# Score keys split by rows and turned by the fetching DMA, in a masked attention kernel

## The chip, the core and the metric

The kernel runs on one core of one Trainium2 chip. Its time is the device time of one execution in microseconds (us): 2068.12 us in the median of 3 runs (2068.08 to 2068.47). Five engines work side by side, each through its own list of instructions: TensorE (PE in the rows, with its weight loads as PEld), VectorE (DVE), ScalarE (ACT), GpSimd (POOL) and SyncE (SP), which here only issues DMA transfers. They wait for one another through semaphores.

## What is computed

The reference, cut to what matters (N = 8192 nodes, D = 256 features, H = 128):

```
Qn = x @ Wq.T / max(norm, 1e-4)          # rows normalised
Kn = x @ Wk.T / max(norm, 1e-4)
att = softmax(where(adj > 0, Kn @ Qn.T, -9e15), axis=1)
prop = att @ x                            # where a row of adj has an edge, else x
g = 0.5 * prop + 0.5 * x
out = layernorm(x + g)                    # no weights, eps 1e-5
```

adj is an 8192 x 8192 matrix of int32, 256 MB, and is read once. In Kn @ Qn.T a row of the output belongs to a key, so the kernel walks over blocks of keys and, for each, over all queries.

## The kernel before

The work is cut into 16 blocks of 512 keys. A block has 32 steps of two tiles, 256 queries, each. In a step TensorE makes the scores of 256 queries against the block's 512 keys (`scores`, lines 858 to 860), ScalarE takes the exponential (line 411), VectorE multiplies by the mask (588), ScalarE casts to a high half in float16 (406), VectorE makes the low half, the rest in float16 (594), and TensorE adds the products with x to the sums (878 to 880 in the first block; 920, 922 and 898 in later ones). The mask comes from adj: SyncE loads it in chunks (line 230, four transfers of 256 KB for two steps, two buffers `raw`), ScalarE packs it (400), and VectorE transposes it in small squares (579).

A score is a product of two float32 numbers, each of which is kept as a high and a low float16 half: queries in `qh` and `ql` for all N, keys in `kk`, which has room for two blocks. The halves are made during the first block, beside its own work, in 32 halves of 256 rows, numbered h (two halves h are one block of keys). In step n of the first block, for the half that is due:

- TensorE projects half n+5 (line 832; into one PSUM bank, so it waits on `normed` for the bank's last user). ScalarE squares it (379), VectorE sums the squares and clamps (554, 556), GpSimd takes the power -1/2 (332), and VectorE multiplies (563, `normalise`). The rows of the half lie on the partitions then, in `qkn(h)`.
- At the end of step n TensorE turns half n+4 (line 845): four 128 x 128 transposes, two of queries and two of keys, into PSUM.
- ScalarE casts the turned queries and the turned keys to their high halves (384, 388), and VectorE takes the low halves (571, 573). For the first two blocks, h < 4, the keys go straight to `kk`. For later ones they go to `k_split`, a buffer for one block with a twin, and SyncE stores them in DRAM (265, `k_store`), one transfer of 256 KB for a block.
- GpSimd and ScalarE split x too (339, 393, 346).

The order is written out by hand, engine by engine, in the loops over n. The order of TensorE in a step is: scores(n), the products of step n-2 for one half of the features, project(n+5), the products for the other half, transpose(n+4).

In blocks 1 to 14 SyncE fetches the halves of the next block's keys in the middle of the block (line 287, `load_k`): a plain copy of 256 KB from DRAM to `kk`, 14 times in all. It stands in SyncE's list between two loads of adj. TensorE waits for it (`k_next`) at the start of the block that uses it.

Of the kernel before, what the change touches and what calls it, by code (L numbers as in the profile page):

```python
# [9 lines left out]

def adjacency_attention(nc, x, x_t, adj, w_t_q, w_t_k, out):


# [19 lines left out]
    H = w_t_q.shape[1]  # L33
    P = 128
# [21 lines left out]
    E_OUT = 29  # L56
    AHEAD = 5
    XT = 4
    EB = 4
# [10 lines left out]
                              r=QUADS, b=BLOCKS, c=LANES, t=TB, q=QUADS, x=CHUNKS, w=CW)  # L70
    k_store = nc.dram_tensor("k_split", (BLOCKS, P, 2 * ROWS), FP16, kind="Internal").ap()

    ctx = ExitStack()
    with ctx:
# [54 lines left out]
        xt_4 = y[:, 2:4, :]  # L129
        k_split = [acc_s[:, 2 + u, :].bitcast(FP16) for u in range(2)]  # L130

# [26 lines left out]

        def k_place(h):
            b = h // 2  # L160
            return kk[:, b, :] if b < 2 else k_split[b % 2]

# [5 lines left out]
        rn_ready, normed, transposed = sem("rn_ready"), sem("normed"), sem("transposed")  # L168
        split_hi, split_lo = sem("split_hi"), sem("split_lo")
        x_diff, x_hi, x_lo = sem("x_diff"), sem("x_hi"), sem("x_lo")  # L170
        k_stored = [sem("k_stored0"), sem("k_stored1")]
# [50 lines left out]
        def _(sp):  # L222
# [32 lines left out]
            for n in range(STEPS):  # L255
                h = n + 8
                if h < STEPS:
                    sp.wait_ge(projected, h - XT + 1)
                    load_xt(h)
                if n % 2 == 1:  # L260
                    b = n // 2 + 1
                    if 2 <= b < BLOCKS:

                        sp.wait_ge(split_lo, 2 * b + 2)
                        sp.dma_start(k_store[b], k_split[b % 2]).then_inc(k_stored[b % 2], 16)
                    b = n // 2 + 2
                    if b < BLOCKS:
                        sp.wait_ge(x_lo, 2 * (b - 2) + 2)
                        load_x(xs[b % 2], b, xs_loaded[b % 2])
                if n % CHUNK_STEPS == CHUNK_STEPS - 1 and n < STEPS - 1:  # L270
                    c = (n + 1) // CHUNK_STEPS + 2
                    sp.wait_ge(adj_packed, CHUNK_STEPS * (c - 1))
                    load_adj(c // CHUNKS, c % CHUNKS, c % 2)
# [10 lines left out]
            def load_k(nxt):  # L284

                sp.wait_ge(scores_ready, STEPS * (nxt - 1))
                sp.dma_start(kk[:, bass.ds(nxt % 2, 1), :].rearrange("p a n -> p (a n)"), k_store[nxt])\
                  .then_inc(k_next, 16)
# [86 lines left out]
        def _(act):  # L375
# [5 lines left out]
            def split(h):  # L381
                b, u = h // 2, h // 2 % 2
                act.wait_ge(transposed, h + 1)
                nc.scalar.copy(qh[:, HK * h:HK * (h + 1)], qk_t(h)[:, 0:HK]).then_inc(split_hi, 1)
                if b >= 4:
                    act.wait_ge(k_stored[u], 16 * (b // 2 - 1))
                at = HK * (h % 2)
                nc.scalar.copy(k_place(h)[:, at:at + HK], qk_t(h)[:, HK:2 * HK]).then_inc(split_hi, 1)

# [91 lines left out]
            for n in range(STEPS):  # L481
# [13 lines left out]
                if n + AHEAD < STEPS:  # L495
                    square(n + AHEAD)
                x_high(n)
                if n == 1:
# [52 lines left out]
        def _(dve):  # L551
# [7 lines left out]
            def normalise(h):  # L559
                dve.wait_ge(rn_ready, h + 1)  # L560

                wait(dve, transposed, {1: 0, 2: 1, 3: 2, 4: 3}.get(h, h))
                nc.vector.tensor_tensor(qkn(h).rearrange("p (a h) -> p a h", h=H),
                                        qk_p(h).rearrange("p (a h) -> p a h", h=H),
                                        rn[:, h % 2].unsqueeze(2).to_broadcast([P, TB, H]), ALU.mult).then_inc(normed, 1)

            def split(h):
                at = HK * (h % 2)

                dve.wait_ge(split_hi, 2 * h + 2)  # L570
                nc.vector.tensor_tensor(ql[:, HK * h:HK * (h + 1)], qk_t(h)[:, 0:HK], qh[:, HK * h:HK * (h + 1)],
                                        ALU.subtract)
                nc.vector.tensor_tensor(k_place(h)[:, ROWS + at:ROWS + at + HK], qk_t(h)[:, HK:2 * HK],  # L573
                                        k_place(h)[:, at:at + HK], ALU.subtract).then_inc(split_lo, 1)

# [126 lines left out]
            for n in range(STEPS):  # L702
# [8 lines left out]
                if n + AHEAD < STEPS:  # L711
                    sum_squares(n + AHEAD)
                if n % CHUNK_STEPS == CHUNK_STEPS - 1:
                    transpose_mask(n_c + CHUNK_STEPS, n // CHUNK_STEPS % 2 ^ 1)
# [100 lines left out]
        def _(pe):  # L815
# [20 lines left out]
            def transpose(h):  # L836
# [3 lines left out]
                if h >= 2:  # L840

                    pe.wait_ge(split_lo, h - 1 if h <= 4 else h)
                for a in range(2):
                    for j in range(STEP):
                        last = nc.tensor.transpose(qk_t(h)[:, HK * a + P * j:HK * a + P * (j + 1)],
                                                   qkn(h)[:, (2 * j + a) * H:(2 * j + a + 1) * H], ident[:])
# [229 lines left out]
```

## Time and profile before

| | |
|---|---|
| median of 3 runs | 2068.12 us |
| the profiled execution's own time | 2068.16 us |
| its span | 2066.4 us |
| TensorE busy | 2046.8 us, 99% |
| VectorE busy | 1785.6 us, 86% |
| ScalarE busy | 1714.2 us, 83% |
| GpSimd busy | 133.7 us, 6% |
| SyncE's queue, share of 16 DMA engines | 68.2% |
| bytes read and written in DRAM | 297.53 MB, 12.06 MB |
| granted clock of TensorE | 0.998 of full speed |

The first block takes some 207 us of the span, a later one 122.5 us (the 14 fetches of keys are issued from 247.0 to 1839.1 us, one in each). GpSimd is busy in the first block alone. A busy TensorE means that some matmul is under way: matmuls overlap, so that the distance between the starts of two of them, and not the length of one, is what one costs.

### The profile page before, as it was taken

To read this page: it belongs to the slowest core of one execution; us is meant where nothing else is said; L and a number is where in the kernel's file an instruction comes from. 1 tells how busy PE (TensorE), PEld (TensorE's weight loads), DVE (VectorE), ACT (ScalarE), POOL (GpSimd) and SP (SyncE) were. 2 spreads that over 40 slices of the span, in tenths; PEclk is the share of its full clock that TensorE was granted. 3 is DMA by queue.
4 is the path that set the end of the run, shared out by engine and by line. 5 is a ranking of instruction groups with operands and counts; after the bars stand their busy time and mean duration, and the time that the engine had idled before them with its cause. 6 is when DMAs were issued, how large, how long until landed. Compare 5 with 4: busy or idle time off the path is not lost.

```text
span 2066.4 us, 35907 instructions
## 1 busy us (share of the span) xinstructions
PE 2046.8 (99%) x11288; PEld 1130.9 (55%) x11288; DVE 1785.6 (86%) x2252; ACT 1714.2 (83%) x2177; POOL 133.7 (6%) x139
## 2 busy tenths in 40 slices
PE   8999999999999999999999999999999999999998
PEld 5555455555555555555555555555555555555676
DVE  6777998989989898898989899898998989889776
ACT  6767888888888888888888888888888888888786
POOL 4455000000000000000000000000000000000000
PEclk9999999999999999999999999999999999999999
DMA  9877766776676766766676676667667676666673
GB/s 211 192 193 174 158 139 147 148 157 147 136 159 142 157 139 146 157 138 151 142 162 142 137 157 142 153 144 154 147 140 156 136 162 143 146 147 142 143 147 69
DMA packets 563408, 310.29 MB, mean 150 GB/s; under 512 B 20512, under 2 KB 553504, under 8 KB 563360
## 3 DMA queue, kind: packets, MB, share of 16 engines
q1 hardware_dynamic: 559744, 301.28, 68.2%
q10 hardware_dynamic: 3616, 8.39, 1.3%
q8 instruction: 27, 0.44, 0.1%
q14 instruction: 21, 0.17, 0.0%
HBM read 297.53 MB, written 12.06 MB: 150 GB/s over the span
## 4 chain that ended last, share of the span: by engine, by line
PE 97%; DVE 1%; ACT 1%; issue 1%; POOL 0%; ACTq 0%; POOLq 0%; DVEq 0%
PE acc L920 16%; PE acc L922 16%; PE acc L898 15%; PE sc L860 11%; PE sc L859 11%; PE sc L858 11%; PE acc L832 3%; PE acc L936 2%; PE acc L940 2%; PE acc L938 2%; PE acc L878 1%; PE acc L879 1%; PE acc L880 1%; PE acc L951 1%; PE acc L953 1%; PE acc L952 1%
## 5 line engine op out<-in xcount | busy, mean ns | idle before, releaser
L588 DVE SCALAR_TENSOR_TENSOR ex<-mask,ex 128x1024 f32<-128x1024 int8 x512 | 629.0, 1228 | 201.3 <-ACT ex L411 199.2
L411 ACT ACTIVATE ex<-sc 128x1024 f32<-128x1024 f32 x512 | 524.1, 1024 | 323.7 <-PE sc L860 293.9
L594 DVE TENSOR_TENSOR pl<-ex,ph 128x1024 f16<-128x1024 f32 x512 | 624.2, 1219 | 8.9 <-ACT ph L406 8.9
L920 PE MATMUL acc<-ph,xh 128*128 128x512 f16 x1568 | 594.3, 379 | 0.0
L922 PE MATMUL acc<-pl,xh 128*128 128x512 f16 x1568 | 594.3, 379 | 0.0
L400 ACT ACTIVATE packed<-raw 128x1024 int8<-128x1024 int32 x512 | 542.6, 1060 | 1.4 <-DMA raw<-adj 1.4
L406 ACT CAST ph<-ex 128x1024 f16<-128x1024 f32 x512 | 532.5, 1040 | 0.4 <-DVE ex L588 0.4
L858 PE MATMUL sc<-kk,qh 128*128 (+1 forms) x1024 | 388.4, 379 | 0.1
L859 PE MATMUL sc<-kk,qh 128*128 (+1 forms) x1024 | 388.4, 379 | 0.0
L860 PE MATMUL sc<-kk,ql 128*128 (+1 forms) x1024 | 388.4, 379 | 0.0
L922 PEld LDWEIGHTS acc<-pl,xh 128*128 128x128 f16 x1568 | 153.4, 98 | 185.0
L920 PEld LDWEIGHTS acc<-ph,xh 128*128 128x128 f16 x1568 | 153.4, 98 | 185.0
L898 PE MATMUL acc<-ph,xl 128*128 128x256 f16 x784 | 213.7, 273 | 1.1 <-DVE t_sum L617 1.1
L898 PE MATMUL acc<-xt,t_sum 128*128 128x256 f16 x1176 | 192.4, 273 | 0.0
L579 DVE STREAM_TRANSPOSE mask<-packed 128x512 int32<-128x512 int32 x256 | 180.1, 703 | 0.2 <-ACT packed L400 0.2
L860 PEld LDWEIGHTS sc<-kk,ql 128*128 128x128 f16 x1024 | 100.3, 98 | 121.0 <-issue 0.3
L858 PEld LDWEIGHTS sc<-kk,qh 128*128 128x128 f16 x1024 | 100.3, 98 | 74.8 <-DVE kk L573 0.5
L859 PEld LDWEIGHTS sc<-kk,qh 128*128 128x128 f16 x1024 | 100.3, 98 | 74.6 <-issue 0.3
L634 DVE TENSOR_TENSOR xt<-ph 128x1024 f16<-128x1024 f16 x196 | 134.0, 684 | 0.0
L362 POOL TENSOR_TENSOR rstd<-var_e,minus_half 128x4 f32<-128x4 f32 x15 | 15.1, 1006 | 1800.3 <-DVE var_e L681 1800.3
L898 PEld LDWEIGHTS acc<-xt,t_sum 128*128 128x128 f16 x1176 | 115.1, 98 | 13.3
L898 PE MATMUL acc<-ph,t_sum 128*128 128x256 f16 x392 | 106.8, 273 | 0.0
(116 smaller groups left out, 1968.2 us busy)
## 6 DMA issues: line engine op xcount, KB each, us to landing
raw<-adj SPq DMA_DIRECT2D x1024, 256.0 KB, 4.5
y<-x SPq DMA_DIRECT2D x92, 128.0 KB, 4.7
xt<-x_t SPq DMA_DIRECT2D x31, 256.0 KB, 5.5
out<-y ACTq DMA_DIRECT2D x60, 128.0 KB, 2.3
t_sum<-x SPq DMA_DIRECT2D x32, 128.0 KB, 2.7
k_split<-acc_s SPq DMA_DIRECT2D x14, 256.0 KB, 5.4
kk<-k_split SPq DMA_DIRECT2D x14, 256.0 KB, 4.7
xt<-x SPq DMA_DIRECT2D x4, 128.0 KB, 5.1
```

The costliest lines, as they stand in the source:

```text
L400: nc.scalar.activation(packed[:, slot, g * part:g * (part + 1), :], raw[slot][:, g * part:g * (part + 1), :], ACT.Sign).then_inc(adj_packe ...
L406: nc.scalar.copy(ph[:, slot, :], ex[:, slot, :]).then_inc(hi_done, 1)
L411: nc.scalar.activation(ex[:, s % EB, :], sc[:, (s + 1) % 2].rearrange("p a n -> p (a n)"), ACT.Exp, scale=1.0 / SCALE ** 2).then_inc(exp_d ...
L579: nc.vector.transpose(mask[:, slot].rearrange("p r b -> p (r b)").bitcast(INT32), packed[:, slot].rearrange("p g w -> p (g w)").bitcast(IN ...
L588: nc.vector.scalar_tensor_tensor(both, mask[:, slot, :, STEP * pair:STEP * (pair + 1)].rearrange("p n a -> p a n"), 0.0, both, ALU.is_gt, ...
L594: nc.vector.tensor_tensor(pl[:, slot, :], ex[:, slot, :], ph[:, slot, :], ALU.subtract)\
L858: nc.tensor.matmul(place, q_hi, k_hi, start=True, stop=False)
L859: nc.tensor.matmul(place, q_hi, k_lo, start=False, stop=False)
L860: last = nc.tensor.matmul(place, q_lo, k_hi, start=False, stop=True)
L898: return nc.tensor.matmul(place, features, exps, start=start, stop=last_step, skip_group_check=True)
L920: nc.tensor.matmul(acc[:, f, :], x_hi_f, ph[:, slot, cols], start=False, stop=False, skip_group_check=True)
L922: nc.tensor.matmul(acc[:, f, :], x_hi_f, pl[:, slot, cols], start=False, stop=False, skip_group_check=True)
```

## The change

The keys of halves 4 to 31 are no longer turned by TensorE. ScalarE and VectorE split them where they lie, with rows on the partitions (`keys_high`, `keys_low`), from `qkn(h)` in SBUF into `k_rows`. SyncE stores them by rows, 512 rows of 256 numbers for a block, and the fetch for a later block is a transposing DMA (`dma_start_transpose`) where it was a plain one. Queries are turned as before. The first two blocks' keys, h < 4, are made as before.

```diff
     E_SQ = 23
     E_OUT = 29
     AHEAD = 5
+    K_BY_PE = 4
     XT = 4
     EB = 4
     HK = STEP * P
...
     out_tiles = out.rearrange("(q b c t) d -> b q c (t d)", q=QUADS, b=BLOCKS, c=LANES, t=TB)
     adj_tiles = adj.rearrange("(r b c t) (q x w) -> b x q c t r w",
                               r=QUADS, b=BLOCKS, c=LANES, t=TB, q=QUADS, x=CHUNKS, w=CW)
-    k_store = nc.dram_tensor("k_split", (BLOCKS, P, 2 * ROWS), FP16, kind="Internal").ap()
+    k_store = nc.dram_tensor("k_split", (BLOCKS, ROWS, 2 * H), FP16, kind="Internal").ap()
     ctx = ExitStack()
     with ctx:
...
         qkn_of = [acc_s[:, 1, :], y[:, 0:2, :].rearrange("p t d -> p (t d)")]
         xt_4 = y[:, 2:4, :]
-        k_split = [acc_s[:, 2 + u, :].bitcast(FP16) for u in range(2)]
+        k_rows = [acc_s[:, 2 + u, :].bitcast(FP16).rearrange("p (t w c) -> p t w c", t=TB, w=2) for u in range(2)]
         sums = xt[:].rearrange("p a h c -> p (a h c)").bitcast(FP16)\
                     .rearrange("p (e w k c) -> p e w k c", e=2, w=2, k=4)
...
         def xt_of(h):
             return xt_4 if h == 4 else xt[:, h % XT]
-        def k_place(h):
-            b = h // 2
-            return kk[:, b, :] if b < 2 else k_split[b % 2]
+        def keys(h):
+            return qkn(h).rearrange("p (j a c) -> p j a c", j=STEP, a=2)[:, :, 1, :]
+        def k_row(h):
+            return k_rows[h // 2 % 2][:, STEP * (h % 2):STEP * (h % 2 + 1)]
         w_loaded, warm_set = sem("w_loaded"), sem("warm_set")
         const_set, ident_set = sem("const_set"), sem("ident_set")
...
         projected, squared, summed, clamped = sem("projected"), sem("squared"), sem("summed"), sem("clamped")
         rn_ready, normed, transposed = sem("rn_ready"), sem("normed"), sem("transposed")
         split_hi, split_lo = sem("split_hi"), sem("split_lo")
+        k_high, k_low = sem("k_high"), sem("k_low")
         x_diff, x_hi, x_lo = sem("x_diff"), sem("x_hi"), sem("x_lo")
         k_stored = [sem("k_stored0"), sem("k_stored1")]
...
                     b = n // 2 + 1
                     if 2 <= b < BLOCKS:
-                        sp.wait_ge(split_lo, 2 * b + 2)
-                        sp.dma_start(k_store[b], k_split[b % 2]).then_inc(k_stored[b % 2], 16)
+                        sp.wait_ge(k_low, 2 * b + 2 - K_BY_PE)
+                        sp.dma_start(k_store[b].rearrange("(t p) e -> p t e", t=TB),
+                                     k_rows[b % 2].rearrange("p t w c -> p t (w c)")).then_inc(k_stored[b % 2], 16)
                     b = n // 2 + 2
                     if b < BLOCKS:
                         sp.wait_ge(x_lo, 2 * (b - 2) + 2)
...
             def load_k(nxt):
                 sp.wait_ge(scores_ready, STEPS * (nxt - 1))
-                sp.dma_start(kk[:, bass.ds(nxt % 2, 1), :].rearrange("p a n -> p (a n)"), k_store[nxt])\
+                sp.dma_start_transpose(kk[:, bass.ds(nxt % 2, 1), :].rearrange("p a (w n) -> p (a w) n", w=2), k_store[nxt])\
                   .then_inc(k_next, 16)
             def later_block(i, first=0, more_k=True):
...
                 nc.scalar.activation(sq, qk_p(h), ACT.Square).then_inc(squared, 1)
             def split(h):
-                b, u = h // 2, h // 2 % 2
                 act.wait_ge(transposed, h + 1)
                 nc.scalar.copy(qh[:, HK * h:HK * (h + 1)], qk_t(h)[:, 0:HK]).then_inc(split_hi, 1)
+                if h < K_BY_PE:
+                    at = HK * (h % 2)
+                    nc.scalar.copy(kk[:, h // 2, at:at + HK], qk_t(h)[:, HK:2 * HK]).then_inc(split_hi, 1)
+            def keys_high(h):
+                b = h // 2
+                act.wait_ge(normed, h + 1)
                 if b >= 4:
-                    act.wait_ge(k_stored[u], 16 * (b // 2 - 1))
-                at = HK * (h % 2)
-                nc.scalar.copy(k_place(h)[:, at:at + HK], qk_t(h)[:, HK:2 * HK]).then_inc(split_hi, 1)
+                    act.wait_ge(k_stored[b % 2], 16 * (b // 2 - 1))
+                nc.scalar.copy(k_row(h)[:, :, 0, :], keys(h)).then_inc(k_high, 1)
             def x_high(h):
                 b, t = h // 2, 2 * (h % 2)
...
                     pack(CHUNK_STEPS * c, c % 2, n % CHUNK_STEPS)
                 if n + AHEAD < STEPS:
                     square(n + AHEAD)
+                if n + 4 < STEPS:
+                    keys_high(n + 4)
                 x_high(n)
                 if n == 1:
...
                 dve.wait_ge(rn_ready, h + 1)
                 wait(dve, transposed, {1: 0, 2: 1, 3: 2, 4: 3}.get(h, h))
+                wait(dve, k_low, h - K_BY_PE)
                 nc.vector.tensor_tensor(qkn(h).rearrange("p (a h) -> p a h", h=H),
                                         qk_p(h).rearrange("p (a h) -> p a h", h=H),
                                         rn[:, h % 2].unsqueeze(2).to_broadcast([P, TB, H]), ALU.mult).then_inc(normed, 1)
             def split(h):
-                at = HK * (h % 2)
-                dve.wait_ge(split_hi, 2 * h + 2)
-                nc.vector.tensor_tensor(ql[:, HK * h:HK * (h + 1)], qk_t(h)[:, 0:HK], qh[:, HK * h:HK * (h + 1)],
-                                        ALU.subtract)
-                nc.vector.tensor_tensor(k_place(h)[:, ROWS + at:ROWS + at + HK], qk_t(h)[:, HK:2 * HK],
-                                        k_place(h)[:, at:at + HK], ALU.subtract).then_inc(split_lo, 1)
+                dve.wait_ge(split_hi, min(h + 1, K_BY_PE) + h + 1)
+                last = nc.vector.tensor_tensor(ql[:, HK * h:HK * (h + 1)], qk_t(h)[:, 0:HK], qh[:, HK * h:HK * (h + 1)],
+                                               ALU.subtract)
+                if h < K_BY_PE:
+                    at = HK * (h % 2)
+                    last = nc.vector.tensor_tensor(kk[:, h // 2, ROWS + at:ROWS + at + HK], qk_t(h)[:, HK:2 * HK],
+                                                   kk[:, h // 2, at:at + HK], ALU.subtract)
+                last.then_inc(split_lo, 1)
+            def keys_low(h):
+                dve.wait_ge(k_high, h - K_BY_PE + 1)
+                nc.vector.tensor_tensor(k_row(h)[:, :, 1, :], keys(h), k_row(h)[:, :, 0, :], ALU.subtract)\
+                  .then_inc(k_low, 1)
             def transpose_mask(n_c, slot):
                 dve.wait_ge(adj_packed, n_c + CHUNK_STEPS)
...
                     low(n - 1, (n - 1) % EB)
                 if n + AHEAD < STEPS:
                     sum_squares(n + AHEAD)
+                if n + 4 < STEPS:
+                    keys_low(n + 4)
                 if n % CHUNK_STEPS == CHUNK_STEPS - 1:
                     transpose_mask(n_c + CHUNK_STEPS, n // CHUNK_STEPS % 2 ^ 1)
...
                 if h >= 2:
                     pe.wait_ge(split_lo, h - 1 if h <= 4 else h)
-                for a in range(2):
+                for a in range(2 if h < K_BY_PE else 1):
                     for j in range(STEP):
                         last = nc.tensor.transpose(qk_t(h)[:, HK * a + P * j:HK * a + P * (j + 1)],
                                                    qkn(h)[:, (2 * j + a) * H:(2 * j + a + 1) * H], ident[:])
```

Three places show how the instructions move. The first is TensorE at the end of a step of the first block; `ident` is the matrix that a transpose needs, and `acc` the PSUM it goes to. Before:

```order
L880 MATMUL acc<-ph,xl 128x512
L845 MATMUL acc<-ident,acc_s 128x128 [waits split_lo,normed]
L845 MATMUL acc<-ident,acc_s 128x128 x3
L858 MATMUL sc<-kk,qh 128x512 [waits exp_done,split_lo]
L859 MATMUL sc<-kk,qh 128x512
L860 MATMUL sc<-kk,ql 128x512
L858 MATMUL sc<-kk,qh 128x512
```

and now:

```order
L908 MATMUL acc<-ph,xl 128x512
L873 MATMUL acc<-ident,acc_s 128x128 [waits split_lo,normed]
L873 MATMUL acc<-ident,acc_s 128x128
L886 MATMUL sc<-kk,qh 128x512 [waits exp_done,split_lo]
L887 MATMUL sc<-kk,qh 128x512
L888 MATMUL sc<-kk,ql 128x512
L886 MATMUL sc<-kk,qh 128x512
```

Four transposes (one row and its x3) have become two; nothing else on TensorE moves.

The second is VectorE, from the multiplication by the inverse norms of an odd step to that of the next. Before:

```order
L563 TENSOR_TENSOR acc_s<-acc,rn 128x512 [waits transposed,rn_ready]
L571 TENSOR_TENSOR ql<-acc,qh 128x256 [waits split_hi]
L573 TENSOR_TENSOR acc_s<-acc,acc_s 128x256
L588 SCALAR_TENSOR_TENSOR ex<-mask,ex 128x1024 [waits mask_ready,exp_done]
L594 TENSOR_TENSOR pl<-ex,ph 128x1024 [waits hi_done]
L554 TENSOR_REDUCE ss<-acc_s 128x4 [waits squared]
L556 TENSOR_SCALAR ss_c<-ss 128x4 [waits summed]
L579 STREAM_TRANSPOSE mask<-packed 128x512 [waits masked,adj_packed]
L563 TENSOR_TENSOR acc_s<-acc,rn 128x512 [waits transposed,rn_ready]
```

and now:

```order
L582 TENSOR_TENSOR acc_s<-acc,rn 128x512 [waits k_low,transposed,rn_ready]
L589 TENSOR_TENSOR ql<-acc,qh 128x256 [waits split_hi]
L614 SCALAR_TENSOR_TENSOR ex<-mask,ex 128x1024 [waits mask_ready,exp_done]
L620 TENSOR_TENSOR pl<-ex,ph 128x1024 [waits hi_done]
L571 TENSOR_REDUCE ss<-acc_s 128x4 [waits squared]
L573 TENSOR_SCALAR ss_c<-ss 128x4 [waits summed]
L599 TENSOR_TENSOR acc_s<-acc_s 128x2x128 [waits k_high]
L605 STREAM_TRANSPOSE mask<-packed 128x512 [waits masked,adj_packed]
L582 TENSOR_TENSOR acc_s<-acc,rn 128x512 [waits k_low,transposed,rn_ready]
```

The subtraction for the keys has left its place behind that for the queries and stands between the clamp (`ss_c`) and the transpose of the mask; it waits for ScalarE's cast of the keys, and the next multiplication also waits for it.

The third is ScalarE in an even step. Before:

```order
L411 ACTIVATE ex<-sc 128x1024 [waits lo_done,scores_ready]
L384 CAST qh<-acc 128x256 [waits transposed]
L388 CAST acc_s<-acc 128x256 [waits k_stored1]
L406 CAST ph<-ex 128x1024 [waits masked,av_done]
L400 ACTIVATE packed<-raw 128x1024 [waits mask_ready,adj_loaded1]
L379 ACTIVATE acc_s<-acc 128x512 [waits summed,projected]
L393 CAST xh<-t_sum 128x2x255 [waits x_diff]
```

and now:

```order
L426 ACTIVATE ex<-sc 128x1024 [waits lo_done,scores_ready]
L392 CAST qh<-acc 128x256 [waits transposed]
L421 CAST ph<-ex 128x1024 [waits masked,av_done]
L415 ACTIVATE packed<-raw 128x1024 [waits mask_ready,adj_loaded1]
L388 ACTIVATE acc_s<-acc 128x512 [waits summed,projected]
L403 CAST acc_s<-acc_s 128x2x128 [waits k_stored0,normed]
L408 CAST xh<-t_sum 128x2x255 [waits x_diff]
```

The cast of the keys has gone from ahead of the cast to `ph` to the place behind the square. It now reads SBUF and takes the wait for the store of two blocks ago with it.

On SyncE the list keeps its order; the fetch has another kind. Before:

```order
L230 DMA raw<-adj 32x16x128 [waits adj_packed]
L230 DMA raw<-adj 32x16x128 x3
L287 DMA kk<-k_split 128x1024 [waits scores_ready]
L230 DMA raw<-adj 32x16x128 [waits adj_packed]
L230 DMA raw<-adj 32x16x128 x3
```

and now:

```order
L238 DMA raw<-adj 32x16x128 [waits adj_packed]
L238 DMA raw<-adj 32x16x128 x3
L296 DMA_TRANSPOSE kk<-k_split 128x2x512 [waits scores_ready]
L238 DMA raw<-adj 32x16x128 [waits adj_packed]
L238 DMA raw<-adj 32x16x128 x3
```

What stands behind the fetch in the queue is the same load of adj as before.

## Rows read from the trace of the kernel before

**Rows 1.** the page: busy time, and the chain that ended last.
```profile
PE 2046.8 (99%) x11288; PEld 1130.9 (55%) x11288; DVE 1785.6 (86%) x2252; ACT 1714.2 (83%) x2177; POOL 133.7 (6%) x139
...
PE 97%; DVE 1%; ACT 1%; issue 1%; POOL 0%; ACTq 0%; POOLq 0%; DVEq 0%
```

**Rows 2.** busy time of each engine in the stretch of 24 equal steps.
```profile
31.62:180.88 149.26, 149.26 (x720) 88.02 (x721) 116.57 (x180) 105.78 (x167) 75.00 (x73) 1.00 0.79 190
```

**Rows 3.** who waited for whom, 50 to 174 us: total, times, longest.
```profile
PEld acc L832 <- issue: 7.9, 20, 0.4
```

**Rows 4.** PE and its weight loads, 99 to 106 us: start us, length us.
```profile
100.03 1.97 PE L832 MATMUL acc<-t_sum,xt 128*128 128x256 f32 x8
101.84 0.38 PE L878 MATMUL acc<-ph,xh 128*128 128x512 f16 x1
...
103.13 0.60 PE L845 MATMUL acc<-ident,acc_s 128*128 128x128 f32 x4
103.57 0.38 PE L858 MATMUL sc<-kk,qh 128*128 128x512 f16 x1
...
105.94 0.38 PE L880 MATMUL acc<-ph,xl 128*128 128x512 f16 x1
...
106.22 0.19 PEld L832 LDWEIGHTS acc<-t_sum,xt 128*128 128x128 f32 x1 [0.40 <-issue]
```

**Rows 5.** the other engines, 104 to 112.5 us: same columns.
```profile
104.24 0.71 DVE L579 STREAM_TRANSPOSE mask<-packed 128x512 int32<-128x512 int32 x1
...
105.06 1.02 ACT L411 ACTIVATE ex<-sc 128x1024 f32<-128x1024 f32 x1 [1.76 <-PE sc L860]
...
105.98 0.37 ACT L384 CAST qh<-acc 128x256 f16<-128x256 f32 x1
...
106.24 0.39 ACT L388 CAST acc_s<-acc 128x256 f16<-128x256 f32 x1
...
106.66 0.42 DVE L571 TENSOR_TENSOR ql<-acc,qh 128x256 f16<-128x256 f32 x1 [0.55 <-ACT acc_s L388]
...
107.33 1.25 DVE L588 SCALAR_TENSOR_TENSOR ex<-mask,ex 128x1024 f32<-128x1024 int8 x1
...
108.41 0.61 ACT L379 ACTIVATE acc_s<-acc 128x512 f32<-128x512 f32 x1
...
109.64 0.67 DVE L554 TENSOR_REDUCE ss<-acc_s 128x4 f32<-128x512 f32 x1
...
110.34 0.17 DVE L556 TENSOR_SCALAR ss_c<-ss 128x4 f32<-128x4 f32 x1
...
111.63 0.69 DVE L563 TENSOR_TENSOR acc_s<-acc,rn 128x512 f32<-128x512 f32 x1 [1.12 <-POOL rn L332]
```

**Rows 6.** the instructions of line 845, transposes by PE: ns min/median/max.
```profile
L845 PE MATMUL acc<-ident,acc_s x120: 272/273/301, 12.9 to 188.8; 128*128 128x128 f32 x120
```

**Rows 7.** SyncE's queue, 366 to 378 us.
```profile
370.14 0.38 SPq L287 DMA_DIRECT2D kk<-k_split  x1
374.43 2.91 SPq L230 DMA_DIRECT2D raw<-adj  x4
```

**Rows 8.** ScalarE and scores around the fetch, 355 to 400 us.
```profile
359.99 1.02 ACT L411 ACTIVATE ex<-sc 128x1024 f32<-128x1024 f32 x1
...
384.56 1.06 ACT L400 ACTIVATE packed<-raw 128x1024 int8<-128x1024 int32 x1
...
366.06 0.38 PE L858 MATMUL sc<-kk,qh 128*128 x1
```

**Rows 9.** the page's DMA issues (KB each, us to landing) and main queue.
```profile
q1 hardware_dynamic: 559744, 301.28, 68.2%
...
raw<-adj SPq DMA_DIRECT2D x1024, 256.0 KB, 4.5
...
k_split<-acc_s SPq DMA_DIRECT2D x14, 256.0 KB, 5.4
kk<-k_split SPq DMA_DIRECT2D x14, 256.0 KB, 4.7
```


## The prediction

> **What bounds the kernel now.** I read the page first. TensorE is busy for 2046.8 of 2066.4 us, and the chain that ended last is 97% TensorE [rows 1]. So time comes off only where TensorE's own list gets shorter, or where it waits. The change takes work from TensorE in the first block alone, so the second view is that block. Its projections start at 31.62 us and, 24 steps later, at 180.88 us; 149.26 / 24 = 6.22 us a step, with 720 / 24 = 30 matmul records in each, the granted clock at 1.00 and the DMA engines 0.79 busy [rows 2].
>
> TensorE looks full there, but two things hold those 6.22 us, and both must give way. The first is its own list. A 128x512 matmul costs 0.215 us from start to start (six from 101.84 to 103.13), and the four transposes cost 103.57 - 103.13 = 0.44 us. The last matmul before a projection starts at 105.94, so the projection could follow at 106.15; its weight load starts at 106.22 only, after 0.40 us in which the weight loader stood idle [rows 4]. It does so 20 times of 20, 7.9 us in all [rows 3]. A small gap of 0.07 us a step is left open.
>
> What it waits for stands in the third view. From the start of a projection (100.03) to the exponential behind the next scores (105.06) are 5.03 us [rows 4, 5]. From that exponential the way goes on: casts of queries and keys at 105.98 and 106.24, VectorE's first subtraction at 106.66 (it waited for the second cast), the mask at 107.33, the sums of squares at 109.64, the clamp at 110.34, GpSimd's power, the multiplication at 111.63, and the projection at 106.25 + 6.22 = 112.47 [rows 5]; that is 7.41 us. 5.03 + 7.41 = 12.44 = 2 x 6.22: a ring over two steps that is exactly as long as TensorE's list with its gap. A shorter ring alone would give 0.07 us a step; work taken from TensorE counts in the ring half, since that is two steps long.
>
> **The change part by part.** *Transposes of keys.* Of the transposes, 28 halves (4 to 31) lose two of four: 0.44 / 2 = 0.22 us each. The record of one is 273 ns long [rows 6], but they overlap; I go by the distance of starts. TensorE's own list becomes 6.22 - 0.07 - 0.22 = 5.93 us.
> The Trainium skill ("TensorE: Matmul & The Clock Gate", Part 4: PE-mode transpose) gives some 275 ns for a transpose within a kernel. By that, an estimate, two are 0.55 us, and the list would be 5.60 us. The record's length here agrees with it, the spacing doesn't.
>
> *The ring.* It loses the same 0.22 us once in two steps' length. It loses the cast of the keys: VectorE's subtraction started 0.03 us after the second cast's end (106.24 + 0.39) and can start as soon after the first one's (105.98 + 0.37), 0.28 us sooner. And it loses one of two subtractions between 106.66 and 107.33, 0.33 us [rows 5]. 12.44 - 0.22 - 0.28 - 0.33 = 11.61, or 5.81 us a step. That is below 5.93, so TensorE's list decides: 6.22 - 5.93 = 0.29 us a step.
>
> *The two added instructions.* The cast stands behind the square, which starts at 108.41 and takes 0.61 us; ScalarE's next exponential is due after 111, so the cast lies in idle time. No row shows it from SBUF; the nearest is the one from PSUM with as many numbers, 0.37 to 0.39 us [rows 5]. The subtraction stands behind the clamp, where VectorE waits for GpSimd: from 110.34 to 111.63 are 1.29 us. They must hold 0.17 us of clamp, in odd steps the mask's transpose of 0.71, and the subtraction, 0.34 by the like one from PSUM: 1.22, and it fits, narrowly. Bounds for it are the 0.17 of a clamp and the 0.71 of that transpose. At the upper end it overruns by 0.30 us in one of two steps, the ring is 5.81 + 0.15 = 5.96, and 0.03 us a step is lost. I take 0. The new waits on `normed`, `k_high` and `k_low` are for things at least 0.5 us old by this reckoning; the multiplication that waits on `k_low` follows it on the same engine.
>
> *The store.* The same 256 KB in 512-byte pieces, where adj's loads of that size land in 4.5 us and the store before in 5.4 [rows 9]. I take no change: the buffer is wanted again two blocks of keys, some four steps, later. Bounds: none, to 3 us more, still inside that time.
>
> *The first and last steps.* Of 28 pairs of transposes 24 lie in the even stretch: 24 x 0.29 = 7.0 us. The other four are where TensorE waits for VectorE or is full by turns; I take 0.22 each, 0.9 us, between 0 and the 0.61 + 0.22 that the ring loses (3.3 us).
>
> *The transposing fetch,* 14 times, is the unknown; nothing in this trace turns data by DMA. The plain one lands in 4.7 us and is wanted by TensorE half a block of 122.5 us later. So what counts is what stands behind it in SyncE's queue and on the 16 engines: the next load of adj. The fetch is issued at 370.14, and the loads at 374.43: 4.3 us are free [rows 7]. The last of four loads is issued near 376.6 and lands in 4.5 (381.1); the packing that wants it starts at 384.56: 3.4 us more [rows 7, 8, 9]. If ScalarE is late, TensorE's scores at 366.06 want an exponential that ended at 361.01, 5.0 us earlier [rows 8]. So a fetch may hold queue or engines for 4.3 + 3.4 + 5.0 = 12.7 us before TensorE stops. Its time T is bounded below by 4.7 us (the plain fetch); above, if each number of two bytes went as a packet: a packet takes 0.682 x 16 x 2066.4 / 559744 = 0.040 us [rows 1, 9], 131072 / 16 of them 330 us. Between ends so far apart I go by the nearer row, the same bytes to the same place, and cost it at nothing.
> The skill's pages differ on it. "VectorE: DVE Perf Modes", The three transpose paths, gives 1309 ns for a 128x128 square; eight squares would be 10.5 us. "Advanced Engine Details and Errata", X-Bar Transpose (TRN2), says that such transfers are as fast as ordinary ones. No row here shows either. With both the fetch stays under 12.7 us and the sum is the same.
>
> **Sum.** 7.0 + 0.9 = 7.9 us off the profiled execution's 2068.16 (span 2066.4 and 1.8 around it), which is the median's 2068.12 within 0.04. I predict 2060.2 us.
>
> **Rivals.**
> - *DMA becomes the bound of the first block.* The engines are 0.79 busy in that stretch [rows 2]; the same bytes in 5.93 us a step make it 0.83, and the store comes in smaller pieces. Against it: 0.83 is not full, and in the stretch TensorE stands idle only behind the ring [rows 3]. If it held the step at 6.12, a gain of 24 x 0.10 = 2.4 us stays: 2065.7. A fetch of 13.0 to 13.5 us would end there too.
> - *The fetch stops TensorE: slower.* From T = 12.7 us each of 14 fetches costs T - 12.7; the gain is used up at 12.7 + 7.9 / 14 = 13.3 us. At T = 20: 14 x 7.3 = 102 us, less 7.9, is 2162 us; if few of the engines carry it, or it goes in tiny pieces, far more. For it: T has no row, and 14 repetitions make a small stop count. Against it: 12.7 us is nearly three plain fetches.
> - *A transpose costs its whole length,* 2 x 0.273 = 0.55 us a step [rows 6]. Then TensorE's list is 6.22 - 0.07 - 0.55 = 5.60 and the ring of 5.81 decides: 24 x 0.41 = 9.8, and with 0.9 more 2057.5 us. Against it is the spacing [rows 4]. The skill's figure above is nearly the same.
>
> **How the numbers follow.** The forecast 0.62, the dearer transpose 0.06, DMA as bound 0.13, the stopping fetch 0.19. A measurement of this kernel tells apart some 0.2%, 4.1 us. The first two are faster, 0.68; the third is within 0.2%, 0.13; the last slower, 0.19. The forecast's own range is 2058.3 (ring in all, and 1.5 us more at the ends) to 2062.9 (24 x 0.22, the gap stays, nothing at the ends). The whole range, 2057.5 to 2068.5, takes in all but the slower case.
>
> **What would show it.** The projections (line 860 now) 5.93 us apart, 24 times, and no idle weight loader ahead of them; VectorE still waiting for GpSimd ahead of its multiplication; the first block about 8 us shorter and each later one 122.5 us as before; SyncE issuing the next load about 4.3 us after the fetch. Wrong it would be if ScalarE's packing waited for adj in the middle of each block, if the step stayed above 6.1, or if a later block grew.

## The result, and the profile after

| | before | after |
|---|---|---|
| median, 14 runs each on one chip | 2067.47 us (2065.20 to 2071.87) | 2070.37 us (2068.62 to 2074.61) |
| ratio after / before | | 1.0015, 95% interval 1.0008 to 1.0022 |
| span of the profiled execution | 2066.4 us | 2069.1 us |
| TensorE, VectorE, GpSimd busy | 2046.8, 1785.6, 133.7 us | 2042.1, 1806.3, 149.8 us |

The forecast was 2060.2 us, 2057.5 to 2068.5. The kernel got 2.9 us slower, 0.15%, not 8 us faster. (Two executions of later experiments, one of the kernel with plain transfers and the profiled one of "earlier and long list", ran at granted clocks of 0.777 and 0.556; they are left out of what follows.)

The page of the changed kernel, busy time and the chain that ended last:

```profile
PE 2042.1 (99%) x11232; PEld 1124.5 (54%) x11232; DVE 1806.3 (87%) x2252; ACT 1717.2 (83%) x2177; POOL 149.8 (7%) x139
...
PE 92%; DVE 4%; issue 1%; ACT 1%; POOL 1%; DMA 0%; SPq 0%; ACTq 0%; POOLq 0%; DVEq 0%
```

Against [rows 1] TensorE has its 56 transposes less (11232 matmuls for 11288), but the chain now runs 4% through VectorE. VectorE is busy 20.7 us longer and GpSimd 16.1 us, and VectorE has as many instructions as before. So something they did before has become longer.

The stretch of the first block that answers to [rows 2], with the same columns, from the changed kernel:

```profile
30.73:181.89 151.16, 145.64 (x672) 82.78 (x673) 134.32 (x181) 109.92 (x169) 89.40 (x73) 1.00 0.79 187
```

24 steps now take 151.16 us, where they took 149.26. The first is 7.23 us; the others are 6.20 and 6.33 us by turns, 6.26 in the mean. TensorE stands idle for 5.5 us in the stretch (151.16 - 145.64), before never. DMA is 0.79 as before. Two steps in the trace of the changed kernel, VectorE and GpSimd (start us, length us):

```profile
99.71 0.69 DVE L582 TENSOR_TENSOR acc_s<-acc,rn 128x512 f32<-128x512 f32 x1 [0.90 <-POOL rn L341]
100.36 0.42 DVE L589 TENSOR_TENSOR ql<-acc,qh 128x256 f16<-128x256 f32 x1
100.70 1.22 DVE L614 SCALAR_TENSOR_TENSOR ex<-mask,ex 128x1024 f32<-128x1024 int8 x1
101.83 2.06 DVE L620 TENSOR_TENSOR pl<-ex,ph 128x1024 f16<-128x1024 f32 x1
103.81 0.67 DVE L571 TENSOR_REDUCE ss<-acc_s 128x4 f32<-128x512 f32 x1
104.52 0.17 DVE L573 TENSOR_SCALAR ss_c<-ss 128x4 f32<-128x4 f32 x1
104.59 0.42 DVE L599 TENSOR_TENSOR acc_s<-acc_s 128x256 f16<-128x256 f32 x1
...
105.91 0.69 DVE L582 TENSOR_TENSOR acc_s<-acc,rn 128x512 f32<-128x512 f32 x1 [0.28 <-POOL rn L341]
106.68 0.42 DVE L589 TENSOR_TENSOR ql<-acc,qh 128x256 f16<-128x256 f32 x1
107.02 2.05 DVE L614 SCALAR_TENSOR_TENSOR ex<-mask,ex 128x1024 f32<-128x1024 int8 x1
109.00 1.21 DVE L620 TENSOR_TENSOR pl<-ex,ph 128x1024 f16<-128x1024 f32 x1
...
100.76 2.04 POOL L348 TENSOR_TENSOR t_sum<-t_sum 128x510 f32<-128x510 f32 x1
104.77 1.11 POOL L341 TENSOR_TENSOR rn<-ss_c,minus_half 128x4 f32<-128x4 f32 x1 [1.96 <-DVE ss_c L573]
105.85 1.15 POOL L355 TENSOR_TENSOR xl<-t_sum,xh 128x510 f16<-128x510 f32 x1
106.96 1.03 POOL L348 TENSOR_TENSOR y<-y 128x510 f32<-128x510 f32 x1
```

And GpSimd in the kernel before, 104 to 108 us:

```profile
104.38 1.01 POOL L332 TENSOR_TENSOR rn<-ss_c,minus_half 128x4 f32<-128x4 f32 x1 [3.10 <-DVE ss_c L556]
105.35 1.16 POOL L346 TENSOR_TENSOR xl<-t_sum,xh 128x510 f16<-128x510 f32 x1
106.46 1.04 POOL L339 TENSOR_TENSOR y<-y 128x510 f32<-128x510 f32 x1
```

What to see: in each step one of VectorE's two long instructions, the mask (614) or the low half (620), takes 2.05 us instead of 1.22, always the one beside which GpSimd's subtraction of a column from x (`x_less`, line 348; 339 before) runs. Before, that subtraction stood at 106.46 to 107.50, beside VectorE's two subtractions of halves at 106.66 and 107.00 [rows 5]; those read PSUM. It ran into the mask (107.33) by 0.17 us only, and the mask took 1.25.

The two traces are best compared from VectorE's multiplication on (105.42 before, 105.91 now). x_less starts 1.04 us behind it before and 1.05 now: it has not moved. The mask starts 1.91 us behind it before and 1.11 now. Of these 0.80 us, 0.33 are the second subtraction, which the change took away, and 0.47 come from the first one starting sooner (0.77 for 1.24 us behind the multiplication), since it no longer waits for the cast of the keys and the scores come earlier. So the mask now starts at 107.02, just behind x_less at 106.96, and is held until x_less ends at 107.99; in the other step x_less starts second and is held by the mask, and the low half is held by x_less in turn.

What all of these that were held have in common is two inputs in SBUF. The instructions that read one from PSUM, 582 and 589, keep their 0.69 and 0.42 us beside GpSimd's 355. (The sum of squares has no GpSimd instruction beside it here; an experiment below puts one there.) The Trainium skill ("SBUF — State Buffer", Who interferes with whom) states this: VectorE and GpSimd share one pair of SBUF ports; a VectorE instruction with two SBUF inputs and a GpSimd instruction that reads SBUF exclude each other for the whole instruction, and who comes first goes first. By that rule the trace agrees: 1.22 + 0.83 for the mask, 1.03 + 1.01 for x_less. I had not weighed it.

The traces also give the size. The second of a pair is longer by what the first has left when it starts, less some 0.14 us: the mask meets 0.97 us of x_less and takes 0.83 more; x_less at 100.76 meets 1.16 us of the mask and takes 1.01 more; before, the mask met 0.17 us and took 0.03 more. And the kernel before had the full collision too, in its first steps, where VectorE did not wait for the second cast:

```profile
32.05 1.89 DVE L588 SCALAR_TENSOR_TENSOR ex<-mask,ex 128x1024 f32<-128x1024 int8 x1
31.83 1.03 POOL L339 TENSOR_TENSOR y<-y 128x510 f32<-128x510 f32 x1
```

The mask meets 0.81 us of x_less there and takes 0.67 more. So the price could have been read from the trace before the change.

### The profile page after: what moved, and what is told of

It reads as the page before. It is cut to its first block, busy times and chain, and to the rows that moved or that the text cites. A ratio compares the mean times of both kernels' runs of the same rounds, so it can differ in the third digit from the quotient of the medians.

```text
span 2069.1 us, 35806 instructions
## 1 busy us (share of the span) xinstructions
PE 2042.1 (99%) x11232; PEld 1124.5 (54%) x11232; DVE 1806.3 (87%) x2252; ACT 1717.2 (83%) x2177; POOL 149.8 (7%) x139
## 4 chain that ended last, share of the span: by engine, by line
PE 92%; DVE 4%; issue 1%; ACT 1%; POOL 1%; DMA 0%; SPq 0%; ACTq 0%; POOLq 0%; DVEq 0%
PE acc L948 16%; PE acc L950 16%; PE acc L926 14%; PE sc L888 10%; PE sc L887 10%; PE sc L886 10%; PE acc L964 2%; PE acc L968 2%; PE acc L966 2%; PE acc L860 1%; DVE ex L614 1%; PE acc L979 1%; PE acc L980 1%; PE acc L981 1%; DVE pl L620 1%
## 5 line engine op out<-in xcount | busy, mean ns | idle before, releaser
L614 DVE SCALAR_TENSOR_TENSOR ex<-mask,ex 128x1024 f32<-128x1024 int8 x512 | 637.8, 1246 | 202.5 <-ACT ex L426 200.4
L620 DVE TENSOR_TENSOR pl<-ex,ph 128x1024 f16<-128x1024 f32 x512 | 636.6, 1243 | 8.9 <-ACT ph L421 8.9
```

Of the source, the lines that this page charges most:

```text
L614: nc.vector.scalar_tensor_tensor(both, mask[:, slot, :, STEP * pair:STEP * (pair + 1)].rearrange("p n a -> p a n"), 0.0, both, ALU.is_gt, ...
L620: nc.vector.tensor_tensor(pl[:, slot, :], ex[:, slot, :], ph[:, slot, :], ALU.subtract)\
```

## The experiments

Theory A: the collision with x_less takes what the shorter list of TensorE gives. Rival B: the transposing fetch or the store in pieces costs it. Rival C: the ring is long for another reason, the new cast and subtraction (403, 599), and x_less is only beside it. "Small" below means that x_less works on 8 numbers a row in place of 510, so that x is not reduced by its last column; that kernel and its counterpart leave this part of the computation out.

**A small x_less, in the changed kernel and in the one before.** Same edit in both:

```diff
-nc.gpsimd.tensor_tensor(two[:, :, 0:DF], two[:, :, 0:DF], two[:, :, DF:D].to_broadcast([P, 2, DF]),
+nc.gpsimd.tensor_tensor(two[:, :, 0:4], two[:, :, 0:4], two[:, :, DF:D].to_broadcast([P, 2, 4]),
                         ALU.subtract).then_inc(x_diff, 1)
```

> The changed kernel, but GpSimd's subtraction from x (x_less) touches 4 columns of 255 only, so x's halves come out wrong in the rest; everything else is there. Theory A: in the changed kernel this subtraction (1.04 us alone) runs into VectorE's mask and low-half instructions, both with two inputs in SBUF, and each step one of those takes 2.05 us where 1.22 is its own length; with the subtraction gone both are 1.22, the ring over two steps is 12.52 - 0.83 = 11.7, TensorE's list of 5.93 decides, and the time is some 24 x 0.33 = 8 us under the changed kernel: 2062, ratio to before 0.997. Rival B: the inserted subtraction and cast of the keys with their waits lengthen the ring: the step stays 6.26 and the time 2070. Rival C: the transfers (store in 512-byte pieces, turning fetch) cost it: 2070 too.

> The kernel before with the same cut: GpSimd's subtraction touches 4 columns of 255, so x's halves come out wrong in the rest. Theory A: there the subtraction lies under two VectorE instructions that read PSUM and collides with nothing but 0.03 us of the mask; the step stays at 6.22 to 6.19, the time within 1 us of before. If GpSimd's work slowed VectorE in the kernel before as well, this would be several us faster than before, and A would be no account of the change.

Changed kernel with it: 2057.83 us (2056.41 to 2059.13), ratio to before 0.9954 (0.994 to 0.9967). Kernel before with it: 2066.1, ratio 1.0 (0.999 to 1.0009). Busy time by group in the former, 40 to 160 us (count, then busy us and mean ns of one):

```profile
L620 DVE TENSOR_TENSOR pl<-ex,ph 128x1024 f16<-128x1024 f32 x21 | 25.6, 1219 | 0.0
L614 DVE SCALAR_TENSOR_TENSOR ex<-mask,ex 128x1024 f32<-128x1024 int8 x20 | 24.3, 1216 | 0.0
...
L348 POOL TENSOR_TENSOR y<-y 128x8 f32<-128x8 f32 x10 | 2.0, 202 | 0.0
```

The same groups of the changed kernel:

```profile
L620 DVE TENSOR_TENSOR pl<-ex,ph 128x1024 f16<-128x1024 f32 x20 | 32.7, 1635 | 0.0
L614 DVE SCALAR_TENSOR_TENSOR ex<-mask,ex 128x1024 f32<-128x1024 int8 x19 | 31.5, 1656 | 0.0
...
L348 POOL TENSOR_TENSOR y<-y 128x510 f32<-128x510 f32 x10 | 15.4, 1535 | 0.0
```

The steps go from 6.26 to 5.84 us, and the kernel wins 12.5 us on the changed one. In the kernel before, the step goes from 6.22 to 6.20 only. So x_less cost next to nothing there and costs the whole gain here: A holds, and C falls, since 403 and 599 are still in. The gain is larger than the 8 us that I expected, for two reasons. TensorE's list is shorter than I had it, so that the last projection of the stretch comes 9.9 us earlier (171.99 for 181.89). The rest comes behind the stretch, where x_less still runs (and takes 2.04 and 2.02 us in two of the last steps of the changed kernel): the first fetch is issued 12.2 us earlier (236.3 for 248.5). In this kernel the projection starts directly behind the matmul before it:

```profile
101.67 0.38 PE L908 MATMUL acc<-ph,xl 128*128 128x512 f16 x1
101.89 1.89 PE L860 MATMUL acc<-t_sum,xt 128*128 128x256 f32 x8
103.62 0.38 PE L906 MATMUL acc<-ph,xh 128*128 128x512 f16 x1
```

0.22 us behind its predecessor, and the next follows after 1.73 us; in [rows 4] these were 0.28 and more (the weight load came then) and 1.81. The list is 18 matmuls of 128x512 at 0.215 us, two transposes at 0.22 together and the projection at 1.73, 5.82 us; before it was 0.22 more, 6.04, and the ring set 6.22.

**x_less one step earlier, with nothing left out.** GpSimd takes the next step's x_less as soon as the low half is done, when VectorE's sum of squares (one input) begins. In both kernels:

```diff
+x_less(0)
 for n in range(STEPS):
-    x_less(n)
+    if n + 1 < STEPS:
+        wait(pool, lo_done, n)
+        x_less(n + 1)
```

> The changed kernel, nothing left out, with GpSimd's subtraction of the next step's half put ahead of the power, behind VectorE's low half (it waits for lo_done). It then lies under the sum of squares and the clamp, which read one SBUF input or little. Theory A: no instruction of 2.05 us is left, the ring is 11.7 plus about 0.15 for the power that waits for the subtraction to end, 5.93 a step; 24 x 0.3 = 7 us under the changed kernel: 2063 to 2064, ratio to before 0.998. Rivals B and C: 2070, or worse.

> The kernel before with the same move. Theory A: nothing to be won there, since the subtraction collided with nothing; the power comes about 0.1 us later, the ring over two steps 12.54: some 1 us slower than before, 2068.5. If the move helps for another reason than the collision, it helps here too: 2063.

Changed kernel with it: 2063.19 us, ratio 0.9982 (0.9973 to 0.9991). It beats both kernels. Before with it: 2070.63, ratio 1.0019 (1.001 to 1.0029). One step of the former, VectorE and then GpSimd:

```profile
100.20 0.69 DVE L574 TENSOR_REDUCE ss<-acc_s 128x4 f32<-128x512 f32 x1
100.92 0.42 DVE L576 TENSOR_SCALAR ss_c<-ss 128x4 f32<-128x4 f32 x1
...
100.28 1.04 POOL L348 TENSOR_TENSOR y<-y 128x510 f32<-128x510 f32 x1 [2.46 <-DVE pl L623]
101.42 1.11 POOL L341 TENSOR_TENSOR rn<-ss_c,minus_half 128x4 f32<-128x4 f32 x1
```

Mask and low half are back at 1.22 us, and the sum of squares beside x_less takes 0.69 (0.67 alone). But x_less outlasts the sum by 0.4 us and now holds the clamp (576), 4 numbers a row: 0.42 to 0.51 us for 0.17, again what x_less has left (0.40) less some 0.15. The clamp has one tensor input, in SBUF, so two inputs are not the whole of what is held. The ring pays this once in its length; the steps are 5.90 and 6.12, 6.01 in the mean. In the kernel before there were only the 0.03 us at the mask to cure, and the clamp costs 0.34: its steps are 6.28 and 6.46. That is dearer than I expected (2068.5 us), as I had not counted the clamp. The same edit is good in one and bad in the other by the price of one 4-number instruction.

**Plain transfers in the changed kernel** (the keys of later blocks are then not turned):

```diff
-k_store = nc.dram_tensor("k_split", (BLOCKS, ROWS, 2 * H), FP16, kind="Internal").ap()
+k_store = nc.dram_tensor("k_split", (BLOCKS, P, 2 * ROWS), FP16, kind="Internal").ap()
...
-sp.dma_start(k_store[b].rearrange("(t p) e -> p t e", t=TB), k_rows[b % 2].rearrange("p t w c -> p t (w c)"))
+sp.dma_start(k_store[b], k_rows[b % 2].rearrange("p t w c -> p (t w c)"))
...
-sp.dma_start_transpose(kk[:, bass.ds(nxt % 2, 1), :].rearrange("p a (w n) -> p (a w) n", w=2), k_store[nxt])
+sp.dma_start(kk[:, bass.ds(nxt % 2, 1), :].rearrange("p a n -> p (a n)"), k_store[nxt])
```

> The changed kernel with both of its new transfers made as before: the store writes each partition's 2 KB in one piece and the fetch is a plain copy, so that the later blocks get keys that aren't turned and the output is not attention; the splits by rows and everything else stay. Theory A (collision on VectorE and GpSimd) says that the transfers cost nothing: same time as the changed kernel, 2070 within 1 us, steps of 6.26. Rival C (the store's 512-byte pieces or the turning fetch): some 3 us faster, 2067, as before the change.

2070.83 us, ratio 1.0017 (1.0008 to 1.0026), steps 6.20 and 6.33. As slow as with the transposing fetch: B falls. The fetch in the changed kernel (ns min/median/max that SyncE is held, then landing):

```profile
L296 SPq DMA_TRANSPOSE kk<-k_split x14: 1275/1332/2235, 248.5 to 1840.6; - x14
...
DMA to landing us min/median/max: 4.6/4.8/5.8
```

It lands in 4.8 us, where the plain one took 4.7 [rows 9], and holds SyncE for 1.3 us. The next load follows it after 4.4 us:

```profile
371.58 1.36 SPq L296 DMA_TRANSPOSE kk<-k_split  x1
375.94 2.31 SPq L238 DMA_DIRECT2D raw<-adj  x3
```

**Four transposes again in the changed kernel,** with TensorE's list long and the rest as changed:

```diff
-for a in range(2 if h < K_BY_PE else 1):
+for a in range(2):
```

> The changed kernel, but TensorE still makes the two transposes of the keys in every step (nobody reads them). Theory A: TensorE's list is 6.05 us then and still not the bound; the 0.22 us count in the ring over two steps, half a time each step: 24 x 0.11 = 2.6 us slower than the changed kernel, 2073. If TensorE's list were the bound of the changed kernel, 0.22 a step: 5.3 us slower, 2075.5. If the freed time of TensorE were worth nothing: 2070.4.

2070.55 us, ratio 1.0012 (1.0004 to 1.0021), steps 6.33 throughout. The collision falls on the mask in every step now:

```profile
L614 DVE SCALAR_TENSOR_TENSOR ex<-mask,ex 128x1024 f32<-128x1024 int8 x19 | 37.4, 1968 | 0.0
L620 DVE TENSOR_TENSOR pl<-ex,ph 128x1024 f16<-128x1024 f32 x20 | 24.2, 1212 | 0.0
```

Two transposes are worth 6.33 - 6.26 = 0.07 us a step here, not the 0.11 (half of 0.22) that I expected: the ring gets 0.22 us of TensorE, and the mask's collision is 0.08 shorter (1.97 for 2.05). Yet the whole kernel takes as long as the changed one. Of the some 1.6 us that it loses in 23 steps it has 1.0 back in the first (6.19 for 7.23 us), so that its last projection is 0.64 us later (182.53 for 181.89), and 1.16 more at the end, which led to the second question.

**The last step.** In the changed kernel ScalarE's issue of four output transfers near the end takes 2.9 us, and the exponential behind it waits. Rows of the changed kernel:

```profile
2047.04 2.91 ACTq L484 DMA_DIRECT2D out<-y  x4
2050.06 1.02 ACT L426 ACTIVATE ex<-sc 128x1024 f32<-128x1024 f32 x1 [3.05 <-issue]
...
2053.62 0.27 PE L979 MATMUL acc<-xh,ph 128*128 128x256 f16 x1 [1.75 <-DVE pl L620]
```

and of the kernel before:

```profile
2045.54 1.75 ACTq L469 DMA_DIRECT2D out<-y  x4
2047.39 1.02 ACT L411 ACTIVATE ex<-sc 128x1024 f32<-128x1024 f32 x1 [1.88 <-PE sc L860]
...
2050.96 0.27 PE L951 MATMUL acc<-xh,ph 128*128 128x256 f16 x1 [0.59 <-DVE pl L594]
```

TensorE's last wait is 1.16 us longer. The issue is long in every kernel above with 56 transposes less (2.8 to 3.4 us), and in none of those with all of them, the four-transposes kernel included (1.75). It isn't the moment: the four transfers are issued at 2045.79 us in the kernel with plain transfers, with the stop, and at 2045.69 with four transposes, without it. First I suspected the length of ScalarE's own list, and put waits that are already met into it: 24 into the kernel before (shown), 64 into the one with the earlier x_less.

```diff
+for _ in range(24):
+    act.wait_ge(w_loaded, 32)
 for h in range(4):
     square(h)
```

> The kernel before with 24 waits that are fulfilled already put at the start of ScalarE's list, as many as the change added to it. Theory D: in the last step of the changed kernel ScalarE stands still for 3.0 us with nothing that it waits for, and the end is 1.2 us later; that is the fetch of its own instructions, and comes from where the longer list is cut. Then the stop appears here too, and this is 1.2 us slower than before: 2067.7. Rival: the stop belongs to something else in the change (the keys' place, the queue); then none here and no difference.

> The changed kernel with GpSimd's subtraction put earlier, as in the run before, and 64 fulfilled waits more at the start of ScalarE's list. Theory D: the stop of 3 us moves ahead by some eight steps of the last block, where ScalarE's later work takes it up again: 1.2 us less than 2063.2, 2062.0. Rival: nothing changes, 2063.2. Either way faster than before by 0.15 to 0.2%.

2067.3 us (ratio 1.0, 0.9991 to 1.0009) without the stop, and 2063.52 (0.998, 0.9971 to 0.9988) with it, issue 3.26 us. So more of them in ScalarE's list, in these numbers, neither bring the stop nor take it away. Then TensorE's, filled up again with met waits ahead of its first projection:

```diff
+for _ in range(224):
+    pe.wait_ge(warm_set, 1)
 pe.wait_ge(w_loaded, 32)
```

> The kernel with the earlier subtraction of x (2063.2 us), with 224 waits that are already met put into TensorE's list ahead of its first projection, where it waits for its weights' load; they restore the length of list that the 56 removed transposes took away. In every kernel so far without those transposes the last block has a stop of 3.0 to 3.7 us at the exponential (1.75 to 2.9 us of it ScalarE's issue of the four output transfers), and in none with them. Theory E (the stop depends on where an engine's list of instructions stands at that moment, and so on TensorE's length): the stop is gone, TensorE's last wait is back at about 0.6 us, and the kernel takes about 2062 us, 1.2 less. Rival (the stop comes from the moment at which the last block falls, or from something else that the transposes' removal brought): the stop of over 3 us is still there, and the time is 2063 to 2064.

> The changed kernel (2070.4 us) with the same 224 met waits at the start of TensorE's list. Theory E: the last step's stop at the exponential, 3.05 us in the changed kernel, is gone and the time is about 2069.2 us, 1.2 less. Rival: the stop stays and the time is 2070 to 2071. In both, the first block's steps stay at 6.20 and 6.33 us.

The changed kernel with the long list, its start and its end:

```profile
13.53 6.50 PE L862 MATMUL acc<-t_sum,xt 128*128 128x256 f32 x16 [8.62 <-issue]
```

```profile
2057.58 1.75 ACTq L484 DMA_DIRECT2D out<-y  x4
2059.43 1.02 ACT L426 ACTIVATE ex<-sc 128x1024 f32<-128x1024 f32 x1 [1.89 <-PE sc L890]
...
2063.00 0.27 PE L981 MATMUL acc<-xh,ph 128*128 128x256 f16 x1 [0.59 <-DVE pl L620]
```

The stop is gone (issue 1.75 us). The forecast times were missed, 2072.08 us (1.002, 1.0011 to 1.0029) and 2080.1 (1.0057, 1.0043 to 1.0071): I had taken the waits for free, and they hold TensorE for 8.62 us, some 38 ns each. The last projection of the first block is late by 192.45 - 181.89 = 10.56 us against the changed kernel and the end by 2078.5 - 2069.1 = 9.4, so 1.16 us come back behind it, which is TensorE's last wait (0.59 for 1.75). Filling TensorE's list up, with transposes or with waits, takes the stop away; that much is shown. Why is not. The page has 27 packets in the instruction queue for every kernel without the stop and 26 for every one with it, so instructions fetched at that moment are a candidate; no run here tells more.

## Why the prediction was wrong

*What bounds it: right.* A ring of two steps and TensorE's list, nearly equal. The gap was larger than its 0.07 us: 6.22 - 6.04 = 0.18, since the projection behind the idle weight loader is itself 0.08 slower. That is the one thing by which I was too careful: the shorter list would have given 24 x (6.22 - 5.84) = 9.1 us, not 7.0.

*The ring: the step that failed.* The sum had 24 x 0.29 = 7.0 us of gain in the even stretch, and the stretch lost 1.9. I subtracted three terms, 0.22, 0.28 and 0.33 us, and left all else at its length. The first part came out exactly: projection to exponential is 105.36 - 100.55 = 4.81 us, 5.03 less 0.22. The exponential to the projection two steps on is 113.07 - 105.36 = 7.71, where I had 7.41 - 0.28 - 0.33 = 6.80. The removed cast and subtraction are gone as said. In their place stand 0.81 us at the mask (109.00 - 107.02 = 1.98 for 1.17) and 0.10 at the power (1.11 for 1.01 us, beside the new subtraction 599). 4.81 + 7.71 = 12.52 = two steps of 6.26, where I forecast 11.61. With the collision out of the way (the small x_less) two steps are 11.68 us, near the 11.61. I had asked what is late next for TensorE only. I didn't ask what the removed VectorE subtraction, which read PSUM, had stood beside: with the wait ahead of it and its neighbour, it was GpSimd's window for x_less. The rivals had DMA, the fetch and the dearer transpose, and none had GpSimd, which is 6% busy on the page but 75.00 of 149.26 us in this stretch [rows 2]. That number stood in my rows.

*The two added instructions: right in length, wrong in their neighbours.* The cast is 0.40 us, the subtraction 0.42 us as a record and 0.34 from start to start, and they fit behind the clamp in both kinds of step (0.28 and 0.90 us of waiting left). The subtraction costs the ring 0.10 at the power: it has 0.24 us left when the power starts (104.77).

*The store: right.* It lands in 5.7 us (5.4 before) and nobody waits; the plain one changes nothing.

*The transposing fetch at nothing: right.* T is 4.8 us, at the lower of my ends. Of the two pages of the Trainium skill, "Advanced Engine Details and Errata" (X-Bar Transpose (TRN2)), which calls such transfers as fast as regular ones, is borne out by it; the estimate of 10.5 us worked out from "VectorE: DVE Perf Modes" (The three transpose paths) isn't. The slower rival at T over 12.7 us, which held my whole chance of a slower kernel, had the sign and not the cause. Two numbers beside it were off: by the same reckoning a fetch of 13.0 to 13.5 us gives 2064.5 to 2071.5, not 2065.7, and 7.9 us with 1.5 more give 2058.8, not the 2058.3 of the forecast's own range.

*DMA as the bound: wrong.* With the small x_less the step is 5.84 us, with the DMA engines 0.84 busy. *The dearer transpose: wrong.* In that kernel's full list two transposes take 0.22 us (104.91 to 105.13), the spacing of starts.

*The ends.* Forecast -0.9 us. The even stretch starts 0.89 us earlier (30.73 for 31.62), its first step is 1.01 longer, the other 23 lose 0.04 each, 0.9 in all; 0.43 more is lost between its last projection (181.89 for 180.88) and the fetch of [rows 7] (371.58 for 370.14), and 1.16 in the last step. -0.89 + 1.01 + 0.9 + 0.43 + 1.16 = 2.6 of the span's 2.7 us. In the first step ScalarE's packing waits for a load of adj, before and after:

```profile
33.02 1.06 ACT L400 ACTIVATE packed<-raw 128x1024 int8<-128x1024 int32 x1 [1.43 <-DMA raw<-adj]
33.43 1.06 ACT L415 ACTIVATE packed<-raw 128x1024 int8<-128x1024 int32 x1 [2.12 <-DMA raw<-adj]
```

In the changed kernel the square, the sum and the multiplication behind it come late by it. With the long list this wait isn't there and the first step is 6.18 us; with four transposes it is 0.40 us and the step 6.19. So I put the 1.01 us down to the load; no experiment changed it alone. I had no term for the last step, and nothing in the trace before told of it.

## What to carry to other kernels

Where VectorE and GpSimd work side by side, list for each instruction whether its inputs lie in PSUM or SBUF. Lay GpSimd's under those of VectorE that read PSUM, or under a reduction; keep them off those with two inputs in SBUF, and off a clamp from SBUF to SBUF, which was held though it has one. Compare the places from a common event on, not by the clock of the trace. What is taken out there, an instruction or a wait, may be what kept two others apart; before it is counted as a gain, write down what GpSimd does in its window, and where that goes. Small instructions count too: a clamp of 4 numbers that waits out a long neighbour sits on the path like a large one. And look for the collision in the steps that are not even: here the trace before the change already had it.

## What the hardware showed that I had not expected

- A collision is not a slowdown by a share, but a wait for the other's end: 2.05 for 1.22 us on VectorE, 2.04 for 1.03 on GpSimd, 0.42 to 0.51 for 0.17 us on a clamp of 128x4. In every pair read here the second is longer by what the first has left, less 0.13 to 0.15 us.
- A DMA that turns 512 rows of 256 two-byte numbers lands in 4.8 us, 0.1 more than the plain copy, and holds SyncE for 1.3 us instead of 0.4 [rows 7].
- A wait that is already met costs TensorE some 38 ns (8.62 us for 224) where nothing covers it.
- 56 matmuls less in TensorE's list made ScalarE's issue of four output transfers 1.1 to 1.6 us longer, some 1,860 us later, and filling the list up again cured it. Why is open.
